# A decoder layer on one core: cross attention rewritten as one stream of slots

## The chip, the cores and the metric

One Trainium2 chip, one of its cores. The metric is device microseconds of one execution of the whole program, the median of several runs; the profile is one further execution, taken by the hardware profiler.

## What is computed

A pre-norm decoder layer over 16 batches of 256 rows of width 512, in fp32: differential self attention, cross attention to a context, and a mixture of experts, each added to its input. The change lies in the second:

```python
x = x + attn(layernorm(x), ...)
# cross attention: q = layernorm(x), k = v = context, each (16, 256, 512)
qh = q.reshape(b * 8, 32, 512); kh, vh likewise     # a head is 32 of the 256 rows
qk = einsum('bdm,bdn->bmn', qh, kh) / sqrt(32)      # 512 x 512 scores of each head
ret = einsum('bmn,bcn->bcm', softmax(qk, -1), vh)
x = x + ret.reshape(b, 256, 512)
x = x + ffn(layernorm(x), ...)                      # router logits, 8 experts, a shared one
```

## The kernel before, in words

The program has three stages after one another: `differential_attention`, `cross_attention`, `mlp`. Cross attention works on one batch (256 rows) at a time, on all engines, with semaphores written out by hand; nothing plans the order but the order in which each engine's block is written.

Of a batch, every score is computed twice. **Scores by query** (`c_m`, L1512, 32 of them, 128 queries x 512 keys, one bank of PSUM each) serve only to find each query's maximum: VectorE reduces each bank to a column of `c_mx` (L1382). When all 32 are there, VectorE negates them and splits them in two parts (`negate`, L1390 and L1392), TensorE turns them (`turn_max`), ScalarE copies them out (`max_out`, L1236), and SyncE writes them as rows 96 and 97 beneath the stacked queries `c_q_st` (`place_max`, L1059). **Scores by key** (`c_e`, L1557, again 32) read those rows, so that they come out with the maximum subtracted; ScalarE takes their exponential (`c_probs`, L1298). Four of them are a quad, and there are eight quads to a batch. For each quad TensorE then sums the values (`sum_values`, `c_o`, L1571) and the probabilities (`sum_probs`, `c_l`, L1579), each over four quads in one bank; after quads 3 and 7 ScalarE copies both sums out (`weighted_values`, L1243 and L1244), VectorE inverts (L1399), GpSimd multiplies and adds the residual (L1176, L1178). That gives x2, whose statistics, normalised rows `c_x3n` (L1271), transposes (`turn_x2`), high and low parts (L1257, L1405) and router logits follow.

The operands of both kinds of scores are stacks of high and low parts in fp32r: ScalarE rounds (L1217 for queries, L1221 for the context), GpSimd subtracts (L1164, L1166), and SyncE copies the parts into `c_q_st` and `c_k_st` with 24 DMAs of 128 KB a batch (`stack`, L1051). There are three slots of stacks.

Eight banks of PSUM: two for `c_t` (all transposes and the logits), two for `c_m`, two for `c_e`, one each for `c_o` and `c_l`.

In step b (one pass of `for b in range(B)`) each engine works through quads 0 to 7 of batch b; the scores by query of batch b + 1 are strewn among them by the list `BEATS = [3, 4, 5, 5, 4, 4, 7, 0]`, rows are loaded for batch b + 2, and the tail of batch b - 1 is finished. Quad 0's scores by key are the first thing in a step, ahead of it come the maxima's way to the stack and all of the step before. A prologue computes all scores by query of batch 0 alone.

ScalarE's queue also issues DMAs that prepare the third stage: `arrange_piece` (L125, L127) twice for each of 40 pieces, three pieces a step, `fill_piece` (L136) eight times, and `clear_rows` (L1275), 3.3 MB each, in the first six steps.

Of the kernel before, what the change touches and what calls it, by code (L numbers as in the profile page):

```python
# [138 lines left out]
PREPARED = 16 * (2 * len(expert_pieces()) + E + SLOTS_IN)  # L139
# [789 lines left out]
def cross_attention(nc, x1, context, router, ident, x2, x3, xt, logits_out, weights, w_exp, x_sorted, prepared):  # L929

    M_ITEMS, E_ITEMS, QUAD_ITEMS = 32, 32, 8
    PSLOTS = 4
    BEATS = [3, 4, 5, 5, 4, 4, 7, 0]
    with ExitStack() as ctx:
# [30 lines left out]
        mx = sb("mx", [P, XHEADS * XC], F32)  # L965
# [13 lines left out]
        t_ps = [ps(f"t{i}") for i in range(2)]  # L979
        m_ps = [ps(f"m{i}") for i in range(2)]  # L980
# [3 lines left out]
        consts, fills, gw_step = sem("consts"), sem("fills"), sem("gw_step")  # L984
# [7 lines left out]
        t_full = [sem(f"t_full{i}") for i in range(2)]  # L992
        t_free = [sem(f"t_free{i}") for i in range(2)]
        m_full = [sem(f"m_full{i}") for i in range(2)]
        m_free = [sem(f"m_free{i}") for i in range(2)]
# [12 lines left out]
        def steps(eng, prologue, step, epilogue):  # L1008

            T = Ring(2)
            prologue(T)
            for b in range(B):
                step(T, b, b % 3, b // 3, older=b >= 2, prev=b >= 1, nxt=b + 1 < B, after=b + 2 < B)
            epilogue(T)

        def later(slot, use, n):

            return (slot + n) % 3, use + (slot + n) // 3
# [4 lines left out]
        def _(sp):  # L1026
            sp.dma_start(idf[:], ident).then_inc(consts, 16)
            sp.dma_start(flat(gw_raw[:]), router).then_inc(consts, 16)
# [3 lines left out]
            def load(n):  # L1032
# [4 lines left out]
                sp.wait_ge(lo_ready, n * 2 + 2)  # L1037
# [3 lines left out]
            def stack(n, slot, which):  # L1041


                st, hi, lo, order = ((q_st, qh, ql, (0, 1, 0)), (k_st, kh, kl, (0, 0, 1)))[which]
                if which == 0:
                    sp.wait_ge(st_used, n + 1)
                    sp.sem_inc(passed, 1)
                sp.wait_ge(lo_ready, n * 2 + which + 3)
# [4 lines left out]

            def place_max(T, slot):

                s, u = T.take()
                sp.wait_ge(t_free[s], u + 2)
                for pt in range(2):
                    sp.dma_start(q_st[96 + pt:97 + pt, slot, :, :].bitcast(F32),  # L1059
                                 nm_t[32 * pt:32 * pt + 32, :].bitcast(F32)).then_inc(nm_placed, 16)  # L1060
# [6 lines left out]
            def store_xt(T, n):  # L1067
                for _ in range(2):
                    s, u = T.take()
                    sp.wait_ge(t_free[s], u + 2)  # L1070
                    sp.sem_inc(passed, 1)
                sp.dma_start(rows(xt[0], n), flat(tr_hi[:]).bitcast(F32)).then_inc(xt_stored, 16)
                sp.dma_start(rows(xt[1], n), flat(tr_lo[:]).bitcast(F32)).then_inc(xt_stored, 16)
                T.skip(1)
# [6 lines left out]
            def store_logits(T, n):  # L1081
                s, u = T.take()
                sp.wait_ge(t_free[s], u + 2)
# [3 lines left out]
            def prologue(T):  # L1087
                load(0)
                stack(0, 0, 0)
                stack(0, 0, 1)  # L1090
                for _ in range(2):
                    s, u = T.take()
                    sp.wait_ge(t_free[s], u + 2)
                load(1)
                stack(1, 1, 0)
                stack(1, 1, 1)
                T.skip(2)
                place_max(T, 0)

            def step(T, b, slot, use, older=True, prev=True, nxt=True, after=True):  # L1100
                if after:
                    load(b + 2)
                if prev:
                    store_x2(b - 1)
                for t in range(NT):
# [10 lines left out]
                if after:  # L1116
                    T.skip(2)
# [1238 lines left out]
```

## Time and profile before

| | |
|---|---|
| median of 3 runs | 3455.82 us (3438.89 to 3457.29) |
| the profiled execution | 3445.72 us, its span 3443.6 us |
| TensorE busy | 3127.0 us, 91% of the span |
| VectorE, ScalarE, GpSimd busy | 2074.9, 1652.5, 681.5 us |
| granted TensorE clock, mean | 0.96 |
| cross attention, from its first DMA to its last | 1294 to 2161 us of the span |

A stretch of the program has rows of its own: instructions in order of time with the idle time before each and who ended it, busy time of each engine in a given stretch, and sums of waits by who waited for whom. A matmul's duration is a latency: matmuls overlap, and what one costs is the distance from its start to the next one's start.

### The profile page before, as it was taken

Reading aid. Unit: us, or ns where it says so; the run is one execution under the profiler, and the core shown is the slowest. Engines: PE = TensorE matmul, PEld = TensorE weight load, DVE = VectorE, ACT = ScalarE, POOL = GpSimd, SP = SyncE. Lnnn points to the kernel's source line nnn. Section 1 sums busy time; section 2 is a strip of 40 time slices with the busy share of each in tenths; the row PEclk is TensorE's granted clock in tenths of the full one; section 3 lists DMA queues with packets and bytes.
Section 4 is the critical chain, followed back from the end, with each engine's and each line's share of the span. In section 5 each row is a group of like instructions: output and inputs, shape, how many; then the busy total and the mean of one; then the engine's idle time right before and its main releaser. Section 6 shows DMA issues by size and latency. Waiting matters only on the chain. (4 is left out here: it accounts for less than half of the span.)

```text
span 3443.6 us, 54208 instructions
## 1 busy us (share of the span) xinstructions
PE 3127.0 (91%) x20386; PEld 2148.2 (62%) x20386; DVE 2074.9 (60%) x3376; ACT 1652.5 (48%) x2781; POOL 681.5 (20%) x767
## 2 busy tenths in 40 slices
PE   4999999999999983888888887699999999999999
PEld 3666666666666641333333332588899999988887
DVE  3776776776777643666666664444566666555544
ACT  2455555555555541455555554333466666533332
POOL 1222222222222202222222211163000000011100
PEclk8999999999999995899999999899999999999999
DMA  4334434433433404777765551687366666676642
GB/s 108 61 74 83 79 68 85 80 68 76 83 75 71 79 26 121 228 226 230 198 181 167 149 155 64 228 318 248 145 240 241 246 238 248 232 257 208 213 154 74
DMA packets 288280, 527.06 MB, mean 153 GB/s; under 512 B 70408, under 2 KB 154120, under 8 KB 282904
## 3 DMA queue, kind: packets, MB, share of 16 engines
q1 hardware_dynamic: 217672, 356.46, 38.2%
q0 software_dynamic: 18416, 128.86, 10.2%
q10 hardware_dynamic: 51936, 38.28, 3.6%
q8 instruction: 167, 2.74, 0.3%
q14 instruction: 89, 0.73, 0.1%
HBM read 294.82 MB, written 130.55 MB: 124 GB/s over the span
## 5 line engine op out<-in xcount | busy, mean ns | idle before, releaser
L552 ACT ACTIVATE d_probs<-d_e 128x512 f32<-128x512 f32 x768 | 417.3, 596 | 422.4 <-PE d_e L825 280.0
L673 DVE TENSOR_REDUCE d_mx<-d_m 128x2 f32<-128x512 f32 (+1 forms) x768 | 493.3, 684 | 163.0 <-PE d_m L858 162.0
L2026 DVE TENSOR_TENSOR f_w_lo<-f_raw,f_w_hi 128x1536 fp32r<-128x1536 f32 (+1 forms) x205 | 350.0, 1707 | 271.2 <-ACT f_w_hi L1972 271.1
L1382 DVE TENSOR_REDUCE c_mx<-c_m 128x1 f32<-128x512 f32 x512 | 329.0, 679 | 191.4 <-PE c_m L1512 191.3
L1298 ACT ACTIVATE c_probs<-c_e 128x512 f32<-128x512 f32 x512 | 289.7, 599 | 212.0 <-PE c_e L1557 196.1
L2219 PE MATMUL f_bank<-f_xh,f_w_hi 128*128 128x512 f32 (+2 forms) x1640 | 341.5, 330 | 22.6 <-DVE f_w_lo L2026 20.3
L1972 ACT CAST f_w_hi<-f_raw 128x1536 fp32r<-128x1536 f32 (+1 forms) x205 | 295.6, 1442 | 125.1 <-PE f_bank L2237 111.4
L2219 PE MATMUL f_bank<-f_xh,f_w_lo 128*128 128x512 f32 (+2 forms) x1640 | 338.7, 329 | 0.0
L2219 PE MATMUL f_bank<-f_xl,f_w_hi 128*128 128x512 f32 (+2 forms) x1640 | 338.3, 328 | 0.0
L2219 PEld LDWEIGHTS f_bank<-f_xh,f_w_hi 128*128 128x128 f32 (+1 forms) x1640 | 263.1, 184 | 56.8 <-issue 23.0
L1512 PE MATMUL c_m<-c_k_st,c_q_st 96*128 96x512 f32 x512 | 251.3, 497 | 28.7 <-DVE c_mx L1382 20.7
L2219 PEld LDWEIGHTS f_bank<-f_xh,f_w_lo 128*128 128x128 f32 (+1 forms) x1640 | 259.1, 185 | 27.7
L2219 PEld LDWEIGHTS f_bank<-f_xl,f_w_hi 128*128 128x128 f32 (+1 forms) x1640 | 259.0, 185 | 27.7
L1557 PE MATMUL c_e<-c_q_st,c_k_st 98*128 98x512 f32 x512 | 222.7, 448 | 55.6 <-ACT c_probs L1298 28.9
L2001 ACT CAST f_h_hi<-f_h 128x512 fp32r<-128x512 f32 (+2 forms) x205 | 102.3, 499 | 332.7 <-DVE f_h L2175 332.7
L2237 PE MATMUL f_bank<-f_w_hi,f_h_hi 128*128 128x512 f32 (+1 forms) x586 | 229.5, 392 | 1.5 <-DVE f_acc L2049 1.5
L2237 PE MATMUL f_bank<-f_w_lo,f_h_hi 128*128 128x512 f32 (+1 forms) x586 | 229.2, 391 | 0.0
L2237 PE MATMUL f_bank<-f_w_hi,f_h_lo 128*128 128x512 f32 (+1 forms) x586 | 228.2, 389 | 0.0
L1512 PEld LDWEIGHTS c_m<-c_k_st,c_q_st 96*128 96x128 f32 x512 | 101.8, 199 | 197.9 <-DVE c_mx L1382 134.6
L811 PE MATMUL d_e<-d_q_st,d_k_st 50*128 50x512 f32 x768 | 193.8, 499 | 32.1 <-ACT d_probs L552 30.1
L847 PE MATMUL d_m<-d_k_st,d_q_st 48*128 48x128 f32 (+1 forms) x2048 | 203.0, 296 | 11.1 <-DVE d_mx L673 7.7
L877 PE MATMUL d_o<-d_probs,d_v_sb 128*32 128x512 f32 x1536 | 210.2, 621 | 0.0
(195 smaller groups left out, 4894.2 us busy)
## 6 DMA issues: line engine op xcount, KB each, us to landing
f_raw<-weights_in SPq DMA_DIRECT2D x88, 768.0 KB, 5.3
d_q_st<-d_q_tr SPq DMA_DIRECT2D x128, 256.0 KB, 5.6
x_sorted_scratch<-c_zrow ACTq DMA_DIRECT2D x6, 3328.0 KB, 11.2
f_rows_in<-x_sorted_scratch SPq DMA_DIRECT2D x78, 256.0 KB, 3.1
y_sorted_scratch<-f_acc SPq DMA_DIRECT2D x78, 256.0 KB, 2.4
d_x_sb<-x_in SPq DMA_DIRECT2D x64, 256.0 KB, 4.6
d_q_st<-d_q_tr SPq DMA_DIRECT2D x128, 128.0 KB, 5.3
c_q_st<-c_qh SPq DMA_DIRECT2D x128, 128.0 KB, 3.4
```

The lines of the kernel that those rows point to most:

```text
L552: a.activation(probs[:, g % PSLOTS, gi, :], e_ps[e % 2][:], ACT.Exp, scale=HD ** -0.5).then_inc(e_free[e % 2], 1)
L673: v.tensor_reduce(mx[:, h % 2, br, first:first + count, t], m_ps[slot][:].rearrange("p (a k) -> p a k", a=count), AX_X, ALU.max).then_inc( ...
L847: mm(m_ps[banks_[br][0]][:, a * n:a * n + n], q_st[lo:hi, s, first + a, t * P:t * P + P], k_st[lo:hi, par, half * HALF_G + gi, 0:n], start ...
L877: ins = mm(o_ps[to:to + 32, :], v_sb[:, h // 2 % SLOTS, kt, h % 2 * HALF_G + 2 * gp + g2, :], probs[:, g % PSLOTS, 2 * g2 + br, :], start= ...
L1298: a.activation(probs[:, ps_, j, :], e_ps[s][:], ACT.Exp, scale=XROWS ** -0.5).then_inc(e_free[s], 1)
L1382: v.tensor_reduce(mx[:, i:i + 1], m_ps[s][:], AX_X, ALU.max).then_inc(m_free[s], 1)
L1512: mm(m_ps[s][:], q_st[0:96, slot, h, c * P:c * P + P], k_st[0:96, slot, h, :], start=True, stop=True).then_inc(m_full[s], 1)
L1557: mm(e_ps[s][:], k_st[0:98, slot, 4 * t + j, c * P:c * P + P], q_st[0:98, slot, 4 * t + j, :], start=True, stop=True).then_inc(e_full[s], 1)
L1972: a.copy(w_of(w_hi, u), raw_of(u)).then_inc(w_hi_done, 1)
L2026: v.tensor_tensor(w_of(w_lo, u), raw_of(u), w_of(w_hi, u).bitcast(F32), ALU.subtract).then_inc(w_lo_done, 1)
L2219: ins = mm(dst, w[:, col:col + u.width], x[:, at % 2, c, 0:u.tokens], start=(m == 0), stop=(m == len(parts) - 1))
L2237: ins = mm(y_of(u.kind, u.n, t)[:], part[0:u.width, s, t * P:t * P + P], w[0:u.width, at:at + D], start=(u.first and m == 0), stop=(u.last ...
```

## The change

Cross attention becomes one stream of slots: every engine runs `for b in range(-3, B + 2): for q in range(8): step(b, q)`, with no prologue and no epilogue; a step with nothing alive does nothing. What it does in a slot (b, q):

- TensorE: four scores by query and four by key in alternation, with the sums of values of quad q between the second and third pair, then the sums of probabilities; then at most one turn (transposes or logits). The scores by key are those of the quad after q, so quad 0 of batch b + 1 stands in slot 7 of b. The scores by query of batch n begin in slot 5 of step n - 2 and end in slot 4 of step n - 1 (`EARLY = 3`); `BEATS` is gone.
- PSUM: three banks for `c_m` instead of two, one for `c_t` instead of two; the order of the uses of both is computed once (`PLACE`).
- VectorE: two maxima, one other piece of work, two maxima. `c_mx` has two buffers, the reciprocals go in quarters of 128 columns instead of halves of 256. The maxima are negated in slot 5.
- ScalarE: two exponentials, the copies out of PSUM, two exponentials, then rounding and normalising. Both `c_t` copies of a pair stand in different slots.
- The tail of a batch (x3n's turn, parts, logits) is spread from slot 6 of the next step to slot 4 of the one after that.
- SyncE: the context's stack goes first and the queries' second, both in slot 0; rows are loaded three batches ahead.
- The DMAs of `arrange_piece` and `fill_piece` are issued by GpSimd instead of ScalarE; `clear_rows` stays with ScalarE.

```diff
-    M_ITEMS, E_ITEMS, QUAD_ITEMS = 32, 32, 8
-    BEATS = [3, 4, 5, 5, 4, 4, 7, 0]
+    M_ITEMS, QS, BEAT, EARLY = 32, 8, 4, 3
+    M_BANKS = 3
+    PSLOTS, AHEAD = 4, 3
...
-        t_ps = [ps(f"t{i}") for i in range(2)]
-        m_ps = [ps(f"m{i}") for i in range(2)]
+        t_ps = ps("t")
+        m_ps = [ps(f"m{i}") for i in range(M_BANKS)]
...
+        def steps(step):
+            for b in range(-AHEAD, B + 2):
+                for q in range(QS):
+                    step(b, q)
...
+        def scores_in(b, q):
+            n, first = (b + 1, BEAT * (q + EARLY)) if q < QS - EARLY else (b + 2, BEAT * (q - QS + EARLY))
+            return [(n, i) for i in range(first, first + BEAT)] if live(n) else []
...
 # SyncE
+            def step(b, q):
+                if q == 0 and live(b + 2):
+                    stack(b + 2, 1)
+                    stack(b + 2, 0)
+                if q == 1 and live(b - 2):
+                    store_xt(b - 2)
+                if q == 2 and b >= -2 and live(b + 3):
+                    load_context(b + 3)
...
+                if q == 5 and live(b + 1):
+                    place_max(b + 1)
...
+                if q == 7 and live(b + 4):
+                    load_rows(b + 4)
 # GpSimd
+                if q == 3 and live(b - 1):
+                    residual(b - 1, 1)
...
+                if live(b) and q in (0, 2, 5):
+                    arrange_piece(pool, 3 * b + (0, 2, 5).index(q), weights, w_exp, prepared)
...
+                if q == 6 and live(b + 3):
+                    context_lo_part(b + 3)
+                if q == 7 and live(b + 3):
+                    query_lo_part(b + 3)
 # ScalarE
+            def step(b, q):
+                g = quad_after(b, q)
+                if g is not None:
+                    exponentials(g, (0, 1))
+                if q == 0 and live(b - 1):
+                    weighted_values(b - 1, 1)
+                if q == 4 and live(b):
+                    weighted_values(b, 0)
+                if q in (1, 2) and live(b + 2):
+                    context_out(b + 2, q - 1)
...
+                if g is not None:
+                    exponentials(g, (2, 3))
...
+                if q == 5 and live(b + 1):
+                    max_out(b + 1)
+                if q == 5 and live(b - 1):
+                    normalise_x2(b - 1)
+                if q == 5 and live(b + 3):
+                    context_hi_part(b + 3)
+                if q == 7 and live(b + 3):
+                    query_hi_part(b + 3)
 # VectorE
+            def step(b, q):
+                scores = scores_in(b, q)
+                maxima(scores[:2])
+                if q == 5 and live(b + 1):
+                    negate(b + 1)
...
+                if q == 4 and live(b - 1):
+                    x2_statistics(b - 1)
...
+                if q == 7 and live(b + 3):
+                    x1_normalise(b + 3)
+                maxima(scores[2:])
 # TensorE
+            def step(b, q):
+                g, scores = quad_after(b, q), scores_in(b, q)
+                for j in range(4):
+                    if j == 2 and q == 5 and live(b + 1):
+                        turn_max(b + 1)
+                    if j == 2 and live(b):
+                        sum_values(QS * b + q)
+                    if scores:
+                        score_by_query(*scores[j])
+                    if g is not None:
+                        score_by_key(g, j)
+                if live(b):
+                    sum_probs(QS * b + q)
+                if q in (0, 1) and live(b + 2):
+                    context_turned(b + 2, q)
...
```

How the order of the instructions moves, at the two places that matter below. TensorE before, from the last quads of a step over its end into the next step (a name stands for out <- operands; `c_nm` are the negated maxima, `c_ctx_sb` the context's rows):

```order
L1512 MATMUL c_m<-c_k_st,c_q_st 128x512
L1571 MATMUL c_o<-c_probs,c_vt 32x512 x4
L1512 MATMUL c_m<-c_k_st,c_q_st 128x512 x2
L1579 MATMUL c_l<-c_probs,c_ones 32x512 x4
L1495 MATMUL c_t<-c_idf,c_ctx_sb 128x128 x8
L1495 MATMUL c_t<-c_idf,c_nm 128x128
L1571 MATMUL c_o<-c_probs,c_vt 32x512 x4
L1579 MATMUL c_l<-c_probs,c_ones 32x512 x4
L1557 MATMUL c_e<-c_q_st,c_k_st 128x512 x4
```

TensorE after, slot 5 of a step, in which the maxima of the next batch are turned:

```order
L1460 MATMUL c_m<-c_k_st,c_q_st 128x512
L1470 MATMUL c_e<-c_q_st,c_k_st 128x512
L1460 MATMUL c_m<-c_k_st,c_q_st 128x512
L1470 MATMUL c_e<-c_q_st,c_k_st 128x512
L1443 MATMUL c_t<-c_idf,c_nm 128x128
L1484 MATMUL c_o<-c_probs,c_vt 32x512 x4
L1460 MATMUL c_m<-c_k_st,c_q_st 128x512
L1470 MATMUL c_e<-c_q_st,c_k_st 128x512
L1460 MATMUL c_m<-c_k_st,c_q_st 128x512
L1470 MATMUL c_e<-c_q_st,c_k_st 128x512
L1496 MATMUL c_l<-c_probs,c_ones 32x512 x4
```

Before, the turn of the maxima stands two sums ahead of the scores by key that need it; after, two whole slots lie between (those of slots 5 and 6), and scores by query of the batch after next stand on both sides of it.

ScalarE after, from slot 5 of a step to slot 0 of the next (`c_e` is read in twos; x6 runs over slot borders):

```order
L1282 ACTIVATE c_probs<-c_e 128x512 x6
L1250 CAST c_nm_t<-c_t 64x128
L1288 ACTIVATE c_x3n<-c_x_sb,c_shift,c_rstd 128x512 x2
L1238 CAST c_kh<-c_ctx_sb 128x1024
L1282 ACTIVATE c_probs<-c_e 128x512 x6
L1264 CAST c_tr_hi<-c_t 128x512
L1282 ACTIVATE c_probs<-c_e 128x512 x2
L1231 CAST c_qh<-c_xn 128x1024
L1282 ACTIVATE c_probs<-c_e 128x512 x2
L1257 COPY c_o_sb<-c_o 128x512
L1258 COPY c_l_sb<-c_l 128x512
L1264 CAST c_tr_hi<-c_t 128x512
```

Before, the copies of the sums stood ahead of a whole quad of exponentials, and the two roundings and the normalising stood behind quads 2 and 3; now three of these stand together behind slot 5's exponentials, and the copies of the second sums stand behind the first two exponentials of slot 0.

## Rows read from the trace of the kernel before

**Rows 1.** The page's first line.
```profile
span 3443.6 us, 54208 instructions
```

**Rows 2.** SyncE in order of time (start, duration, queue, line): maxima placed, first and last batch; last logits stored.
```profile
1367.37 1.20 SPq L1059 DMA_DIRECT2D c_q_st<-c_nm_t  x2
...
2099.58 1.14 SPq L1059 DMA_DIRECT2D c_q_st<-c_nm_t  x2
...
2160.74 0.32 SPq L1085 DMA_DIRECT2D logits_scratch<-c_lg  x1
```

**Rows 3.** Stretches: length, busy time (instructions) of each engine, clock, DMA share, GB/s.
```profile
1567.00:1616.00 49.00, 41.55 (x220) 17.51 (x221) 32.83 (x51) 26.44 (x47) 12.10 (x12) 0.97 0.79 232
...
1910.00:1960.00 50.00, 43.34 (x225) 18.33 (x226) 33.91 (x53) 28.63 (x52) 12.09 (x12) 0.96 0.63 177
```

**Rows 4.** Waits of weight loads, 1370 to 2140 us: total, times, longest.
```profile
PEld c_m L1512 <- DVE c_mx L1382: 119.1, 225, 1.6
...
PEld c_e L1557 <- ACT c_probs L1298: 70.0, 126, 2.4
...
PEld c_e L1557 <- DMA c_q_st<-c_nm_t: 40.6, 16, 5.0
```

**Rows 5.** TensorE in order of time, in the step that begins at 1612 us and the next.
```profile
1646.46 0.74 PE L1532 MATMUL c_t<-c_tr_hi,c_gw 128*128 128x256 f32 x4
...
1647.50 0.39 PE L1512 MATMUL c_m<-c_k_st,c_q_st 96*128 96x512 f32 x1
1647.73 0.39 PE L1557 MATMUL c_e<-c_q_st,c_k_st 98*128 98x512 f32 x1
...
1649.94 1.06 PE L1571 MATMUL c_o<-c_probs,c_vt 128*32 128x512 f32 x8
1650.83 1.04 PE L1579 MATMUL c_l<-c_probs,c_ones 128*32 128x512 f32 x8
1651.80 0.31 PE L1495 MATMUL c_t<-c_idf,c_lg_t 32*128 32x32 f32 x2
...
1684.34 1.09 PE L1495 MATMUL c_t<-c_idf,c_x3n 128*128 128x128 f32 x8 [1.47 <-ACT c_x3n L1271]
```

**Rows 6.** VectorE in order of time, the same two steps.
```profile
1656.13 2.51 DVE L1382 TENSOR_REDUCE c_mx<-c_m 128x1 f32<-128x512 f32 x4
1658.68 0.37 DVE L1390 TENSOR_SCALAR c_nm<-c_mx 128x32 fp32r<-128x32 f32 x1
1659.08 0.19 DVE L1392 SCALAR_TENSOR_TENSOR c_nm<-c_mx,c_nm 128x32 fp32r<-128x32 f32 x1
...
1669.68 1.27 DVE L1355 BATCH_NORM_STATS2 c_stats<-c_x_sb 128x6 f32<-128x512 f32 x2
...
1675.95 0.99 DVE L1365 TENSOR_SCALAR c_xn<-c_x_sb,c_mv,c_rstd 128x512 f32<-128x512 f32 x2
```

**Rows 7.** ScalarE in order of time, the same two steps.
```profile
1641.08 0.59 ACT L1243 COPY c_o_sb<-c_o 128x512 f32<-128x512 f32 x1 [2.34 <-PE c_l L1579]
...
1648.21 2.43 ACT L1298 ACTIVATE c_probs<-c_e 128x512 f32<-128x512 f32 x4 [2.90 <-PE c_e L1557]
...
1680.47 1.04 ACT L1221 CAST c_kh<-c_ctx_sb 128x1024 fp32r<-128x1024 f32 x1
1682.76 1.52 ACT L1271 ACTIVATE c_x3n<-c_x_sb,c_shift,c_rstd 128x512 f32<-128x512 f32 x2 [1.25 <-POOL c_shift L1158]
```

**Rows 8.** SyncE issuing the queries' stack, with and without a clearing DMA beside it.
```profile
1439.53 5.89 SPq L1051 DMA_DIRECT2D c_q_st<-c_qh  x4
...
1685.01 2.62 SPq L1051 DMA_DIRECT2D c_q_st<-c_qh  x4
```

**Rows 9.** The page's DMA issues: KB each, median us from issue to landing.
```profile
c_q_st<-c_qh SPq DMA_DIRECT2D x128, 128.0 KB, 3.4
```

**Rows 10.** GpSimd's own DMA issues, whole span: busy us, mean ns, idle before.
```profile
L1934 POOL DMA_INDIRECT x_sorted_scratch<-f_rows_in,f_pos x64 | 69.9, 1092 | 19.5 <-issue 19.5
...
L1923 POOL DMA_DIRECT2D f_rows_in<-x_scratch x32 | 18.9, 589 | 94.8 <-DVE f_pos L2162 63.6 <-DMA x_sorted_scratch<-f_rows_in,f_pos 31.2
```

More of the change, by code:

```diff
@@ L1201, in _ @@
+            steps(step)
+            pool.wait_ge(prepared, PREPARED)
         @block.scalar
@@ L1203, in _ @@
             a = nc.scalar
-            act.wait_ge(consts, 32)
+            act.wait_ge(set_up, 32)
             act.wait_ge(fills, 6)
@@ L1341, in _ @@
+            steps(step)
+            act.wait_ge(set_up, 32 + 16 * SLOTS_IN)
         @block.vector
@@ L1477, in _ @@
+            steps(step)
         @block.tensor
@@ L1503, in context_turned @@
-            def context_turned(T, n):
-                pe.wait_ge(ctx_loaded, n * 32 + 32)
-                transposed_activation(T, ctx_sb)
-            def scores_by_query(M, first, count, slot):
-                for i in range(first, first + count):
-                    h, c = divmod(i, XC)
-                    s, u = M.take()
-                    pe.wait_ge(m_free[s], u + 1)
-                    mm(m_ps[s][:], q_st[0:96, slot, h, c * P:c * P + P], k_st[0:96, slot, h, :],
-                       start=True, stop=True).then_inc(m_full[s], 1)
@@ new lines, in sum_probs @@
+            def sum_probs(g):
+                n, q = divmod(g, QS)
+                t, c = divmod(q, XC)
+                if c == 0 and n * NT + t:
+                    pe.wait_ge(sums_out, (n * NT + t) * 2)
+                for j in range(4):
+                    ins = mm(l_ps[32 * j:32 * j + 32, :], ones[:], probs[:, g % PSLOTS, j, :],
+                             start=(c == 0), stop=(c == XC - 1))
+                    if q == QS - 2 and j == 0:
+                        ins.then_inc(st_used, 1)
+                ins.then_inc(p_free[g % PSLOTS], 1)
@@ L1620, in epilogue, with logits @@
-            def epilogue(T):
-                turn_x2(T, B - 1)
-                logits(T)
-                turn_logits(T)
-            steps(pe, prologue, step, epilogue)
+                transposed_activation("rows", n, j, x3n)
+            def logits(n):
+                pe.wait_ge(t_free, PLACE["logits", n, 0] + 1)
+                for k, (a, c) in enumerate([(a, c) for a in (tr_hi, tr_lo) for c in range(DC)]):
+                    ins = mm(t_ps[:, 0:S], gw[:, c, :], a[:, c, :], start=(k == 0), stop=(k == 2 * DC - 1))
+                ins.then_inc(t_full, 1)
@@ L1629 @@
+            steps(step)
 class Unit:
```

573 lines of the change are left out of this document (208 added, 365 removed).

## Prediction

> **What bounds the kernel now.** I read the page first [rows 1], then SyncE's issues in order of time to find how long a batch of cross attention takes, then the busy time of each engine in two such batches, then who waits for whom there, and last the three compute engines in order of time. A batch's maxima are placed once, so the placements are the clock of the stage: from the first to the last there are 15 steps in 2099.58 - 1367.37 = 732.2 us, 48.8 us each [rows 2]. In a stretch of that length no engine is full: VectorE is busy 33 to 34 us, ScalarE 26 to 29, GpSimd 12.1, and the DMA engines 0.79 of the time (39 us) in the first six steps, which also clear rows, and 0.63 (31 us) later [rows 3]. TensorE shows 42 to 43 us, but its durations overlap, so I count it by starts: a score follows the one before it after 0.23 us, the sums of values hold the array 0.89 us and those of probabilities 0.97 us [rows 5]. A quad is thus 8 x 0.235 + 1.86 = 3.74 us, eight are 29.9. The turns add 1.04 (logits, from their start to the next score), twice 1.09 at most (x3n, context) and twice 0.3 (logits and maxima turned): 3.8 [rows 5]. TensorE needs **33.7 us of 48.8**. The other 15 are waits between engines: its weight loads wait 119.1 us for a maximum, 70.0 for an exponential and 40.6 for the placed maxima over the stage [rows 4]. So the stage is bound by the order in which three engines with 28 to 34 us of work meet, not by any of them, and a better order can win at most about 15 us a step.
>
> **What goes, what stays.** Nothing is computed less: the same scores, maxima, exponentials, sums and turns. The waits for a maximum came from bursts (up to seven scores to a quad, two banks, inverses of a half in between); four scores to a slot, three banks and inverses in quarters take most of them away, since VectorE's slot is four maxima (2.51 us [rows 6]) and 0.8 to 2.3 us of other work beside TensorE's 3.74 and more. The wait for the placed maxima goes where quad 0 stands in slot 7 and the maxima are negated in slot 5: more than one slot lies between, over 4 us, and the old wait was at most 5.0, 40.6 / 16 = 2.5 on average [rows 4]. What takes the place of these waits I work out slot by slot. A matmul's result meets its reader 0.48 us after its start (the score at 1647.73, its exponential at 1648.21 [rows 5, 7]); two exponentials take 1.2 us (2.43 / 4 each [rows 7]).
>
> Slot 4: the bank of sums must be copied out before new sums of values, and the copy stands behind two exponentials: 0.7 + 1.2 + 0.6 = 2.5 us into the slot [rows 7], where TensorE is ready after four scores, 0.95. **1.5 us.**
> Slot 0: the same, but later, for ScalarE comes with the queries' rounding behind it. VectorE in slot 7 takes two maxima, a low part that waits for ScalarE's third piece, and normalises (0.99 [rows 6]), to about 4.1 us; the rounding, like the context's 1.04 [rows 7], ends at 5.15, and slot 7 is 3.74 + 0.4 long. ScalarE starts slot 0's exponentials at 1.0 instead of 0.7. **1.8 us.**
> Slot 5: VectorE takes two maxima and negates (1658.68 to 1659.27, 0.6 [rows 6]); the second score is reduced at 1.7, so the turn of the maxima can start at 2.4 instead of 0.95, and all that follows in TensorE's queue waits with it. **1.4 us.** Behind slot 4's statistics (1.27 us and their merging [rows 6]) VectorE has caught up by then, since TensorE itself waited in slot 4.
> Slot 6: behind slot 5's exponentials ScalarE copies the turned maxima out (a small piece, taken as 0.3), normalises x2 (1.52) and rounds the context (1.04 [rows 7]), 2.8 us, and slot 6's exponentials start that much late; the third score by key needs the first one's bank, at 3.6 instead of 2.05. **1.5 us.**
> Slots 1, 2, 3 and 7 have no such meeting: VectorE's 4.2 us at most stands beside TensorE's 4.0 to 4.8.
> The sum is 33.7 + 6.2 = **40.0 us a step**.
>
> **Priced at nothing, and their covers.** The stacks: SyncE starts them when the queries' normalising is over and the next rows are loaded, about 1 us into slot 0; 24 issues at 2.62 / 4 = 0.655 us [rows 8] are 15.7, the last lands 3.4 us later [rows 9], at 20 us, and slot 5 begins at 6.0 + 4.2 + 4.8 + 4.0 + 5.2 = 24 us. The cover is 4 us. Where a clearing DMA runs beside it, four issues took 5.89 instead of 2.62 us [rows 8], 3.3 more, and the six clearing steps need 39 us of DMA time in 40: I charge 1.5 us to each of them, between nothing (the clearing comes in slot 2, near the stack's end) and 5. One bank for the turns: each turn's reader runs in the following slot, so the bank is free a slot ahead; if the copy were late, a turn of up to 1.1 us would wait at a slot's end. The x3n tail spread over nine slots holds up nobody, as its stores are waited for only a step later. ScalarE no longer issues six DMAs a step; it has slack anyway.
>
> The DMAs moved to GpSimd are an operation that the trace of before does not show there. The nearest rows are its own issues, 0.59 us for a plain one of 128 rows of 2 KB and 1.09 for a gathered one [rows 10]. A piece is one copy of 1024 short rows (128 x 8) and one of up to 128. Priced by issues it is 1.2 us, priced by rows at 1.09 / 128 it is 1152 x 8.5 ns = 9.8 us. Three a step make 4 to 29 us, and with its 12.1 [rows 3] GpSimd would hold 16 to 41 of 40 us. I take the plain row per row, 1152 x 4.6 ns = 5.3 us, 28 us in all: hidden, because GpSimd's next work (the residual, the low parts) waits for VectorE and ScalarE longer than that.
>
> **The sum.** 15 steps x 40.0 + 6 x 1.5 = 609 us against 732.2: 123 less. The ends: the scores of batch 0 run on three banks at VectorE's pace, 32 x 0.63 = 20 us [rows 6], and the last step loses one wait for the placement; I take 8 us, between 0 and 15. Together 131 us: from the profiled execution's 3445.7 us that is **3315 us**. The median of the runs lies 10 us above that execution; I put half of that on and say 3320. A measurement of this kernel can tell about 0.5% (17 us) from no change.
>
> **The rivals.**
> The DMA engines set the pace. For it speaks that they are at 0.79 in steps of 48.8 us, so a step of 40 needs 0.97, and that four stack issues already stretch there [rows 3, 8]; against it, that ten steps need only 31 us. If the stack misses slot 5 by about 4 us in each step, a step is 44 and the time 3315 + 60 = 3375 us. The Trainium skill says in "DMA: Bandwidth & Descriptors", section "Issuing engines are not separate DMA queues", that DMAs started by ScalarE, SyncE and GpSimd run on the same 16 engines and interleave; by that, the move to GpSimd frees no bandwidth, and the stretched issues beside a clearing DMA of another queue agree. Chance 0.20.
> The waits are shorter than I make them (VectorE runs ahead in slot 5, ScalarE's tails overlap a TensorE wait that I count anyway): 37 us a step, 3315 - 45 = 3270 us. For it speaks that I added the four waits as though none covered another. Chance 0.18.
> GpSimd becomes the bound, and the kernel slower. The stacks need its low parts, and the maxima need the stacks. The point is (48.8 - 12.1) / 3 = 12.2 us a piece; the price by gathered rows, 9.8, is below it, twice that price, 19.6, would make a step 12.1 + 59 = 71 us for the 13 steps with pieces: 3445.7 + 13 x 22 = 3730 us. Against it speaks that nothing in the rows costs 17 ns a row. Chance 0.07. The Trainium skill gives a reason for it in the same page, section "SWDGE vs HWDGE vs iDMA": of a DMA issued by GpSimd a software loop computes the descriptors, one pair for each piece moved, where ScalarE's are made by hardware. Rows 10 show only long rows, so no row here prices short ones.
> The order wins nothing: VectorE's 33 us and TensorE's 33.7 take turns instead of running side by side, because each slot has a point where one waits for the other, and a step stays near 48 us; 3430 to 3450 us. Against it, three banks let VectorE lag by three scores. Chance 0.05.
>
> **The numbers.** My forecast, 38 to 42 us a step, has 0.50 and gives 3285 to 3345. With the first two rivals, 0.88 are faster; the fourth is no change, 0.05; the third slower, 0.07. The range reaches from a step of 36.5 us (3262) to one of 45 (3390): **3260 to 3395**, which leaves out the last two rivals and some of the tails.
>
> **What will show it.** The placements of maxima after one another should stand 40 us apart (42 in the first six); TensorE's waits should be in slots 0, 4, 5 and 6 by 1.4 to 1.8 us each, named by the copy of the sums, the negated maxima and the exponentials; the wait for the placed maxima should be gone; the stacks should land before slot 5. Wrong would be: weight loads of scores by query waiting for a stack's DMA, GpSimd busy over 35 us a step, or placements 45 us apart and more without either, which would mean that maxima and exponentials hold each other up in the slots that I priced at nothing.

## The result, and the profile after

| | before | after |
|---|---|---|
| median (lowest to highest), 4 runs each | 3453.94 us (3438.89 to 3457.29) | 3329.42 us (3328.65 to 3334.24) |
| ratio of the two, 95% interval | | 0.9644 (0.9627 to 0.9661) |
| profiled execution | 3445.72 us | 3329.83 us |
| mean step, first to last placement | 48.8 us | 41.4 us |

The time fell by 3.6%, and by 115.9 us from one profiled execution to the other. First the page of after, its first lines (busy time, share of the span, instructions):

```profile
span 3328.0 us, 54476 instructions
...
PE 3060.0 (92%) x20386; PEld 2132.5 (64%) x20386; DVE 2069.7 (62%) x3440; ACT 1633.0 (49%) x2781; POOL 743.5 (22%) x855
```

The engines do what they did; only GpSimd has more. Then SyncE of after in order of time: the maxima placed for the first and the last batch, and the last logits stored, which answer to [rows 2]:

```profile
1362.63 1.21 SPq L1089 DMA_DIRECT2D c_q_st<-c_nm_t  x2
...
1982.98 1.14 SPq L1089 DMA_DIRECT2D c_q_st<-c_nm_t  x2
...
2044.37 0.32 SPq L1111 DMA_DIRECT2D logits_scratch<-c_lg  x1
```

Fifteen steps take 1982.98 - 1362.63 = 620.4 us where they took 732.2: 111.9 of the 115.9 us lie here and 4.0 at the ends. From the last placement to the last logits nothing changed, 61.4 us against 61.2. One after another the steps are 37.3, 38.8, 42.5, 45.6, 41.9, 41.3, 43.7, then 41.3 six times with one 42.8 among them, and 38.3. So a whole, undisturbed step is **41.3 us**. Two steps by engine, a clearing and an undisturbed one, against [rows 3] (length, busy time of PE, PEld, DVE, ACT, POOL, clock, DMA share, GB/s):

```profile
1481.00:1527.00 46.00, 40.16 (x227) 16.82 (x219) 32.61 (x55) 25.68 (x50) 16.51 (x18) 0.94 0.89 279
1736.00:1778.00 42.00, 38.24 (x228) 16.37 (x221) 32.33 (x55) 25.68 (x50) 17.08 (x19) 1.00 0.68 190
```

GpSimd is at 17 of 42 us, far from a bound. Who waits for whom is the view that shows where the time came from. All waits of TensorE's weight loads in cross attention, after (1365.26 to 2023.40 us; total, times, longest; "issue" is a gap that no semaphore explains). The stretch is cut like that of [rows 4]: from 2.6 us behind the first placement to 40.4 us behind the last.

```profile
PEld c_m L1460 <- issue: 128.8, 150, 1.7
PEld c_t L1443 <- issue: 60.4, 72, 0.8
PEld c_o L1484 <- ACT c_o_sb L1257: 52.6, 31, 1.9
PEld c_l L1496 <- issue: 46.5, 129, 0.7
PEld c_o L1484 <- issue: 30.4, 84, 0.7
PEld c_e L1470 <- ACT c_probs L1282: 21.2, 40, 1.4
PEld c_t L1443 <- DVE c_nm L1384: 21.1, 14, 1.5
PEld c_t L1516 <- issue: 11.7, 14, 0.8
PEld c_m L1460 <- DMA c_q_st<-c_qh: 6.5, 3, 2.5
PEld c_e L1470 <- issue: 3.5, 3, 1.5
PEld c_e L1470 <- DMA c_q_st<-c_nm_t: 1.2, 2, 0.9
PEld c_m L1460 <- DVE c_mx L1373: 0.3, 1, 0.3
```

The same view of before (1370 to 2140 us), the rows that [rows 4] left out:

```profile
PEld c_l L1579 <- issue: 73.1, 209, 0.7
...
PEld c_m L1512 <- issue: 57.2, 63, 1.7
...
PEld c_o L1571 <- issue: 39.0, 114, 0.7
PEld c_t L1495 <- ACT c_x3n L1271: 34.8, 15, 2.7
PEld c_t L1495 <- issue: 32.6, 43, 0.8
PEld c_t L1532 <- issue: 16.4, 15, 1.7
PEld c_e L1557 <- issue: 3.0, 3, 1.3
PEld c_t L1495 <- DVE c_nm L1392: 1.3, 1, 1.3
```

Added up, this is the ledger of the change. Waits with a name were 265.8 us (119.1 + 70.0 + 40.6 of [rows 4], 34.8 and 1.3 here) and are 102.9: 163 less. Those for a maximum, for the placed maxima and for x3n are gone or nearly so; new are those for the copy of the sums (52.6) and nearly all of those for the negated maxima (21.1). The gaps called issue were 221.3 and are 281.3: 60 more, most of it at the first score by query behind a sum (57.2 to 128.8). In all 487.1 became 384.2, **103 us less, where the fifteen steps lost 112**. The rows that name a wait promised 163; more than a third of that was given back in rows that name nothing. The 9 us left over are no waits of weight loads. TensorE's mean granted clock from the first to the last placement was 0.94 before and is 0.98, which goes the right way, but how much of the 9 us it makes is not shown.

TensorE of after in order of time, in an undisturbed step (slot 7 from 1741.67, slot 0 from 1746.30), shows where gaps of that kind arise:

```profile
1739.36 0.50 PE L1470 MATMUL c_e<-c_q_st,c_k_st 98*128 98x512 f32 x1 [0.21 <-ACT c_probs L1282]
...
1741.67 0.48 PE L1460 MATMUL c_m<-c_k_st,c_q_st 96*128 96x512 f32 x1
...
1742.45 0.39 PE L1470 MATMUL c_e<-c_q_st,c_k_st 98*128 98x512 f32 x1
1742.77 1.06 PE L1484 MATMUL c_o<-c_probs,c_vt 128*32 128x512 f32 x8
1743.77 0.50 PE L1460 MATMUL c_m<-c_k_st,c_q_st 96*128 96x512 f32 x1
1744.11 0.40 PE L1470 MATMUL c_e<-c_q_st,c_k_st 98*128 98x512 f32 x1
1744.34 0.40 PE L1460 MATMUL c_m<-c_k_st,c_q_st 96*128 96x512 f32 x1
1744.57 0.39 PE L1470 MATMUL c_e<-c_q_st,c_k_st 98*128 98x512 f32 x1
1744.89 1.06 PE L1496 MATMUL c_l<-c_probs,c_ones 128*32 128x512 f32 x8
1745.89 0.66 PE L1443 MATMUL c_t<-c_idf,c_x3n 128*128 128x128 f32 x4
1746.30 0.48 PE L1460 MATMUL c_m<-c_k_st,c_q_st 96*128 96x512 f32 x1
...
1748.73 1.06 PE L1484 MATMUL c_o<-c_probs,c_vt 128*32 128x512 f32 x8 [1.24 <-ACT c_o_sb L1257]
```

The sums of values use 32 columns of the array for each of four heads, the scores all 128. A score behind sums starts 1.00 us after them (1742.77 to 1743.77) where sums behind sums come after 0.89 [rows 5]; the next score comes 0.34 later instead of 0.23; and sums start 0.32 behind the last score instead of 0.23. A change there and back costs 0.11 + 0.11 + 0.09 = 0.3 us. Before, both sums of a quad stood together in five quads of eight, and in quads 2, 3 and 6 scores by query stood between them, so it was paid 11 times a step; with values between the second and third pair it is paid 16 times. Five more at 0.3 us are, as an estimate from these rows, 1.5 us a step or 23 us in fifteen steps: only a part of the 60. Gaps that a named wait had covered before are a likely other part (see two banks below); their share was not measured. The Trainium skill says in "TensorEngine Tiling (Array Packing)", section "Key Properties", that changing the tiling mode drains TensorE; by that a price here was to be expected, and these rows agree with it. Slots without a wait are 4.25 us (slot 1: 1752.27 to 1756.93, less 0.41 for a turn).

ScalarE in the same step, where the copy that slot 0's sums wait for stands behind two exponentials:

```profile
1745.71 1.05 ACT L1231 CAST c_qh<-c_xn 128x1024 fp32r<-128x1024 f32 x1
1747.11 1.08 ACT L1282 ACTIVATE c_probs<-c_e 128x512 f32<-128x512 f32 x2 [0.35 <-PE c_e L1470]
1748.08 0.59 ACT L1257 COPY c_o_sb<-c_o 128x512 f32<-128x512 f32 x1
```

SyncE in order of time: the last stack issue of the queries, with a clearing DMA beside it and without (compare [rows 8]):

```profile
1506.49 6.58 SPq L1082 DMA_DIRECT2D c_q_st<-c_qh  x4
...
1746.62 5.37 SPq L1082 DMA_DIRECT2D c_k_st<-c_kh  x8
...
1760.07 2.53 SPq L1082 DMA_DIRECT2D c_q_st<-c_qh  x4
```

An issue of this stack lands later than in [rows 9], by the DMA issues of after (KB each, median us from issue to landing):

```profile
c_q_st<-c_qh SPq DMA_DIRECT2D x128, 128.0 KB, 4.5
```

Undisturbed, the stack is issued by 1762.6 and, with these 4.5 us, landed by about 1767; slot 5 starts at 1772.2, so 5 us are left. With the clearing DMA, issued by ScalarE at 1505.95, it misses slot 5 (TensorE in order of time):

```profile
1519.48 0.50 PE L1460 MATMUL c_m<-c_k_st,c_q_st 96*128 96x512 f32 x1 [1.60 <-DMA c_q_st<-c_qh]
```

Last, GpSimd's new DMA issues by line (1290 to 2060 us; busy us, mean ns), beside [rows 10]:

```profile
L125 POOL DMA_DIRECT2D w_exp_scratch<-weights_in x40 | 36.1, 904 | 3.0 <-issue 3.0
...
L127 POOL DMA_DIRECT2D w_exp_scratch<-weights_in x40 | 21.3, 533 | 0.0
```

A piece is 0.90 + 0.53 = 1.44 us, 4.3 a step.

At the start of the stage, the scores of batch 0 begin 7.8 us earlier than before (the first at 1332.54 instead of 1340.30, of which 1.3 lie ahead of the stage's first load), but from there to the first placement it takes 30.1 us instead of 27.1. The scores of batch 1 stand ahead of the turn of batch 0's maxima, and TensorE waits for their stack:

```profile
1359.34 1.22 PE L1460 MATMUL c_m<-c_k_st,c_q_st 96*128 96x512 f32 x2 [4.28 <-DMA c_q_st<-c_qh]
```

### The profile page after: what moved, and what is told of

Same layout as the page of the kernel before. It is cut to its first block and busy times, and to the rows that moved or that the text cites. A ratio compares the mean times of both kernels' runs of the same rounds, so it can differ in the third digit from the quotient of the medians.

```text
span 3328.0 us, 54476 instructions
## 1 busy us (share of the span) xinstructions
PE 3060.0 (92%) x20386; PEld 2132.5 (64%) x20386; DVE 2069.7 (62%) x3440; ACT 1633.0 (49%) x2781; POOL 743.5 (22%) x855
## 3 DMA queue, kind: packets, MB, share of 16 engines
q0 software_dynamic: 24176, 146.69, 12.5%
q10 hardware_dynamic: 10080, 20.45, 1.6%
## 5 line engine op out<-in xcount | busy, mean ns | idle before, releaser
L1282 ACT ACTIVATE c_probs<-c_e 128x512 f32<-128x512 f32 x512 | 278.3, 594 | 267.6 <-PE c_e L1470 267.4
L2140 PE MATMUL f_bank<-f_xh,f_w_hi 128*128 128x512 f32 (+2 forms) x1640 | 341.8, 331 | 22.9 <-DVE f_w_lo L1947 21.2
L2140 PEld LDWEIGHTS f_bank<-f_xh,f_w_hi 128*128 128x128 f32 (+1 forms) x1640 | 263.4, 184 | 57.2 <-issue 23.2
L1460 PE MATMUL c_m<-c_k_st,c_q_st 96*128 96x512 f32 x512 | 236.2, 473 | 27.5 <-DMA c_q_st<-c_qh 25.4
L1460 PEld LDWEIGHTS c_m<-c_k_st,c_q_st 96*128 96x128 f32 x512 | 102.1, 201 | 181.3 <-issue 128.8
L1470 PE MATMUL c_e<-c_q_st,c_k_st 98*128 98x512 f32 x512 | 206.9, 410 | 4.1 <-ACT c_probs L1282 3.5
```

The source lines that it names most:

```text
L1282: a.activation(probs[:, g % PSLOTS, j, :], e_ps[e % 2][:], ACT.Exp, scale=XROWS ** -0.5).then_inc(e_free[e % 2], 1)
L1460: mm(m_ps[s][:], q_st[0:96, n % 3, h, c * P:c * P + P], k_st[0:96, n % 3, h, :], start=True, stop=True).then_inc(m_full[s], 1)
L1470: mm(e_ps[e % 2][:], k_st[0:98, n % 3, 4 * t + j, c * P:c * P + P], q_st[0:98, n % 3, 4 * t + j, :], start=True, stop=True).then_inc(e_ful ...
L2140: ins = mm(dst, w[:, col:col + u.width], x[:, at % 2, c, 0:u.tokens], start=(m == 0), stop=(m == len(parts) - 1))
```

## The experiments

Ratios are to the kernel before on the same chip (after: 0.9644, 0.9627 to 0.9661); differences in us to after are between medians from different chips. "Steps" are the undisturbed ones. The first load of cross attention lies between 1303 and 1310 us of the span in these runs, so where two runs are close, the steps say more than the whole time.

**Where the sums of values stand.** All behind the fourth pair, together with the sums of probabilities:

```diff
-                    if j == 2 and live(b):
-                        sum_values(QS * b + q)
...
                 if live(b):
+                    sum_values(QS * b + q)
                     sum_probs(QS * b + q)
```

> The sums of values stand behind the fourth pair of scores in every slot, next to the sums of probabilities. My theory: in the changed kernel a slot costs as much with the sums apart (each change from scores to sums and back costs TensorE about 0.3 us, twice a slot) as it would with the sums together and the third score by key waiting 0.5 us for the first exponential, as it did before; but in slots 0 and 4 the copy of the old sums is then done before the sums of values come up, so the waits of 1.24 us there go. 16 x 2 us less: about 3300 us. Rival: the place between the second and third pair is what hides the exponentials; without it six slots lose 0.5 us each, 48 us in all, against 32 won: about 3345 us.

Measured: 3322.33 us, 0.9628 (0.9608 to 0.9648), not told from after, and neither the 3300 of the theory nor the 3345 of the rival. Steps are 38.6 instead of 41.3, but steps 2 to 6 are 43 to 48. The wait for the copy is gone, one change of tiling is saved in each slot, and in its place the third score by key waits for an exponential (1370 to 1980 us):

```profile
PEld c_e L1470 <- ACT c_probs L1282: 75.6, 209, 1.0
PEld c_m L1460 <- DMA c_q_st<-c_qh: 30.4, 6, 7.0
```

A slot without another wait has 4.2 to 4.3 us without its turn, 4.25 in after. So in the slot itself the place between the pairs neither wins nor loses: what sums cover there is about what the change of tiling costs. It loses in slots 0 and 4, as the next run shows.

The same in slots 0 and 4 alone:

```diff
-                    if j == 2 and live(b):
+                    if j == 2 and q not in (0, 4) and live(b):
...
                 if live(b):
+                    if q in (0, 4):
+                        sum_values(QS * b + q)
                     sum_probs(QS * b + q)
```

> Only in slots 0 and 4 do the sums of values stand behind the fourth pair. My theory: the two waits of 1.24 us a step for the copy of the sums go nearly whole, 2.0 us a step and 31 us in all: about 3298 us. Rival: the exponentials are late in these slots anyway (ScalarE copies two sums between them), so that the third score by key takes over the wait: 3325 to 3330 us.

Measured: 3315.07 us, 0.9598 (0.958 to 0.9616). Steps 39.0, 2.3 shorter, and the wait for the copy fell from 48.7 to 8.8 us (1370 to 1980 us): the two waits of 1.24 us are the copy behind two exponentials, and no more. The whole gain is 14 us and not the 31 expected, for steps 3 and 4 are 45: weight loads wait 19.0 us for stacks in the six steps that clear rows.

**The turn of the maxima** behind the fourth pair of slot 5 instead of the second:

```diff
-                    if j == 2 and q == 5 and live(b + 1):
-                        turn_max(b + 1)
...
+                if q == 5 and live(b + 1):
+                    turn_max(b + 1)
                 if live(b):
                     sum_probs(QS * b + q)
```

> The negated maxima are turned behind the fourth pair of slot 5 instead of between the second and third. My theory: the wait of 1.06 us a step for VectorE goes and nothing takes its place, because the maxima are needed only in slot 7: 16 us less, about 3313 us. Rival: the maxima are placed 1 us later than their stack row can bear, and the first score by key of slot 7 waits for them: 3325 to 3335 us.

Measured: 3316.20 us, 0.9600 (0.9581 to 0.9619). Steps 39.9 (some 41.5): slot 5's wait of 1.06 us was on the path, as expected.

**Both edits together.**

> Both: sums of values behind the fourth pair in slots 0 and 4, turn of the maxima behind the fourth pair of slot 5. My theory: the gains add up to 47 us: about 3282 us. Rival: VectorE with 32 us of work a step, or the stacks, which land about 4 us ahead of slot 5, become what the step waits for, and it stays above 3300 us.

Measured: 3295.21 us, 0.9530 (0.951 to 0.955). Steps 37.6 = 41.3 - 2.3 - 1.4, so the two add up in the undisturbed step. In the whole they win 34 us and not 47: steps 3 to 6 are 44.1, 44.9, 44.1 and 41.8, for the stacks come late (1360 to 1960 us):

```profile
PEld c_m L1460 <- DMA c_q_st<-c_qh: 34.2, 7, 8.0
```

**The third bank for scores by query**, `M_BANKS = 2`:

> The changed kernel with two banks for scores by query instead of three; the eighth bank lies idle. My theory: the third bank lets VectorE do up to 1.7 us of other work between two maxima; with two, the first and second scores of a slot wait for the maxima of the third and fourth of the slot before, 0.2 to 0.5 us in most slots: 1 to 3 us a step, 3345 to 3375 us. Rival: the strewing of four scores to a slot alone does it, and the third bank is worth nothing: about 3329 us.

Measured: 3336.18 us, 0.9665 (0.9646 to 0.9684), 7 us above after and not told from it. Weight loads wait 69.5 us for a maximum again, and yet steps are 41.4; TensorE itself waits half a microsecond (1370 to 1980 us):

```profile
PEld c_m L1460 <- DVE c_mx L1373: 69.5, 93, 0.9
...
PE c_m L1460 <- DVE c_mx L1373: 0.5, 3, 0.2
```

The waits stand in the gaps that a change of tiling leaves anyway: named waits of weight loads in the equal stretch are 167.1 us, 64 more than in after, issue gaps 220.4, 61 less. So the rival holds as far as these runs can tell. The first maxima are placed at 1367.93 instead of 1362.63, but the stage's first load already comes 3.9 us later; from the first score to the placement it is 31.5 us instead of 30.1, so the third bank is worth at most some 1.4 us in the fill of batch 0.

**Both sums between the second and third pair**, so that the tiling changes once:

```diff
                     if j == 2 and live(b):
                         sum_values(QS * b + q)
+                        sum_probs(QS * b + q)
...
-                if live(b):
-                    sum_probs(QS * b + q)
```

> The sums of probabilities stand right behind the sums of values, both between the second and third pair; the signal that frees a stack for new rows comes one slot later, for the last scores by key of a batch then follow it. My theory: TensorE pays the change from scores to sums and back once a slot instead of twice, 0.3 us less, but the first scores by key of the next slot then meet their banks too early and wait 0.3 to 0.5 us: within 15 us of 3329. Rival: the exponentials are fast enough and only the change costs: 2.4 us a step less, about 3293 us.

Measured: 3328.95 us, 0.9656 (0.9636 to 0.9676), the same, as expected. Late in the stage steps alternate between 40.1 and 41.8. In the step of 40.1, 1.2 us are saved, though the wait for the copy in slot 0 grew from 1.24 to 1.78 us, so eight changes of tiling fewer are worth that and 0.5, somewhat less than the 2.4 of the rows above; in the other a matmul group of sums that follows a wait of 1.24 us takes 1.93 instead of 1.06 us, and the granted clock there is 0.57 (1809 to 1813 us).

**The DMAs that arrange weights back on ScalarE** (`fill_piece` likewise):

```diff
-                if live(b) and q in (0, 2, 5):
-                    arrange_piece(pool, 3 * b + (0, 2, 5).index(q), weights, w_exp, prepared)
...
+                if live(b) and q in (0, 2, 5):
+                    arrange_piece(act, 3 * b + (0, 2, 5).index(q), weights, w_exp, prepared)
```

> The arranging and filling DMAs go back to ScalarE's queue, behind the exponentials of slots 0, 2, 5 (and 3 for filling). My theory: two issues hold ScalarE 1.2 us and, when the DMA engines are full, up to 3 us; in slots 0, 2 and 3 it has that much slack, in slot 5 its tail already delays slot 6, so that 1 to 2 us a step come on top in 14 steps: 3345 to 3355 us. Rival: as ScalarE has 17 us of slack a step, nothing: about 3329 us.

Measured: 3349.08 us, 0.9701 (0.9681 to 0.972), 20 us slower than after, as expected. Steps 42.2, the earlier ones up to 44.8; scores by key wait for exponentials (1369.92 to 2045.10 us) where after has 21.2:

```profile
PEld c_e L1470 <- ACT c_probs L1278: 32.9, 38, 2.5
```

ScalarE is idle for more than a third of a step and still has no room at one of the three places. Behind slot 5's exponentials the issues push its tail back, and the third score by key of slot 6 waits 1.07 us (at 1800.03) where after has 0.21: the 0.9 us by which the step grew. Behind the issues of slots 0 and 2 it is idle for 1.43 and 1.99 us before its next exponentials.

**The clearing of rows in slot 5** instead of slot 2, behind the stacks: `if q == 5 and 0 <= b < SLOTS_IN`.

> The six DMAs that clear rows are issued in slot 5 instead of slot 2 of the first six steps, when the stacks have landed. My theory: they stretch the queries' stack past slot 5, which costs the three steps from 1439 to 1569 us some 6 us in all with the low clock behind it: about 3322 us. Rival: the DMA engines are near full in these steps wherever the clearing stands, and it delays the placing of the maxima instead: 3329 us or more.

Measured: 3343.48 us, 0.9693 (0.9676 to 0.9711), 14 us slower (17 by the ratios). My theory, that the first steps become like the others, fell, and the rival holds: steps 2 to 7 are 43 to 45. The stack is in time, but the clearing DMA is issued 0.8 us ahead of the placement, which now lands late in six steps (1370 to 1990 us):

```profile
PEld c_e L1470 <- DMA c_q_st<-c_nm_t: 13.2, 6, 2.9
```

**Both late, and the same clearing in 13 parts instead of 6, in slot 6,** behind the placement:

```diff
-SLOTS_IN = 6
+SLOTS_IN = 13
...
-                if q == 2 and 0 <= b < SLOTS_IN:
+                if q == 6 and 0 <= b < SLOTS_IN:
```

> The version with both late places, and the clearing of rows cut into 13 DMAs of 1.5 MB instead of 6 of 3.3 MB, one a step, issued in slot 6. My theory: its undisturbed steps take 37.6 us and its first six 42 on average, only because a clearing DMA of 9 us of DMA time stretches the stack of the same step; half of it, after the placing and ahead of the next stack, fits into each step: 15 x 38 us, some 25 us less than 3295, about 3270 us. Rival: at 37.6 us a step the DMA engines need 31 us without clearing and 35 with a half; as they are idle only while nothing is ready to be moved, every step gives some back and it stays near 3295 us.

Measured: **3263.49 us** (3263.13 to 3266.53), 0.9457 (0.9445 to 0.947): 66 us below after, the fastest of all. This is near the 3270 expected. Twelve of its steps are 37.6, at a DMA share of 0.87 to 0.91, and the weight loads' waits for DMAs are 5.7 us in the whole stage (4.8 of them one wait). The size of the DMA, its slot and the number of steps that it is spread over changed together; a 3.3 MB clearing in slot 6 was not tried, so which of the three did it is not shown.

**The cover of the placement** cut by one slot: maxima negated, turned, copied out and placed in slot 6, scores by query from slot 6 to slot 5, `EARLY = 2`:

```diff
-    M_ITEMS, QS, BEAT, EARLY = 32, 8, 4, 3
+    M_ITEMS, QS, BEAT, EARLY = 32, 8, 4, 2
...
-                if q == 5 and live(b + 1):
+                if q == 6 and live(b + 1):
                     place_max(b + 1)
```

> The changed kernel with the scores by query of a batch one slot later (they begin in slot 6 and end in slot 5), so that the maxima are negated, turned, copied and placed in slot 6 instead of 5 and quad 0 in slot 7 comes right behind. My theory: much of what the change won is this cover; without it the first score by key of slot 7 waits about 3 us for the placed maxima and the x3n turn at the end of slot 6 waits 1 us for the one c_t bank: 3 to 5 us a step, 3375 to 3405 us. Rival: the win came from the even strewing, and the placing takes less than a slot anyway: below 3345 us.

Measured: 3369.32 us, 0.9758 (0.9743 to 0.9773), 40 us slower. A little less than expected. Between the turn of the maxima, in the middle of slot 5, and quad 0 there is a slot and a half in after (not two whole ones), and half a slot here. Steps 44.6. The wait that the change had removed is back (1360 to 2060 us), nearly at the 40.6 of [rows 4]:

```profile
PEld c_e L1471 <- DMA c_q_st<-c_nm_t: 35.3, 16, 2.7
```

**Scores by query strewn unevenly**, 3, 4, 5, 5, 4, 4, 7 and 0 in slots 0 to 7, as in `BEATS`, all else as after:

```diff
+            counts = [4, 7, 0, 3, 4, 5, 5, 4]
+            n, k = (b + 1, q + EARLY) if q < QS - EARLY else (b + 2, q - QS + EARLY)
+            first = sum(counts[:k])
+            return [(n, i) for i in range(first, first + counts[k])] if live(n) else []
...
-                    if scores:
+                    if j < len(scores):
...
+                for at in scores[4:]:
+                    score_by_query(*at)
```

> The changed kernel with as many scores by query in each slot as the kernel before had in that quad (3, 4, 5, 5, 4, 4, 7, 0 in slots 0 to 7), those above four behind the fourth pair; all else as it is. My theory: the even strewing is the other part of the win; with seven in one slot VectorE needs over 6 us where TensorE needs 5, and in the slot with none it idles: 1 to 2 us a step, 3345 to 3360 us. Rival: three banks and 8 us of slack per step for VectorE even it out: within 10 us of 3329.

Measured: 3350.83 us, 0.9706 (0.9688 to 0.9725), 21 us slower, as expected: steps 42.3, the first ones up to 46.5.

**The ledger over the runs.** The sum of all waits of weight loads, in stretches cut like those above, against after, beside the time of the fifteen steps against after: one slot less of cover +34.5 and +40.2 us; uneven +18.6 and +17.3; arranging on ScalarE +13.5 and +17.0; clearing in slot 5 +9.0 and +9.6; two banks +3.3 and +2.1; turn late -14.0 and -15.3; values last in slots 0 and 4 -24.7 and -20.4; both late -31.8 and -26.4; both late with 13 clearings -62.6 and -63.8. The sum follows the steps within 6 us in these nine; its named part does not (two banks +64). It does not follow in the two runs in which both sums stand together in every slot: values last -22.1 and -11.3, both sums in the middle -30.7 and -4.1. There issue gaps fell by 82 and 63 us, while eight changes of tiling fewer are, at 0.3 us, 36 us in fifteen steps by estimate: a gap is not all time. The granted clock is lower in them too, 0.95 and 0.96 from the first to the last placement against 0.98, but one slot less of cover also has 0.96, so what part the clock has stays open.

## Why the prediction was right, and which of its steps were not

The forecast, 3320 us in a range of 3260 to 3395, stands 9 us below the measured 3329.42. The mechanism was right: no engine was the bound, only the order in which three of them met, and most of the waits could go. The step was forecast at 40.0 us and is 41.3. That small error is two larger ones that partly offset each other, so that the total came so near is in part luck.

- **TensorE's own part: 33.7 us forecast, 37.2 measured.** Eight slots at 4.25 are 34.0, turns 3.2. I took a quad at 3.74, with 0.235 us for each score, from starts between equal neighbours; the starts at a change of tiling were in the trace of before too, and I left them out. The change pays them twice a slot. This is the term that was mis-sized. It made the room look larger as well: with 11 such changes at 0.3 us, starts of 0.23 for a score and 0.89 for a sum and 3.2 for the turns, the step of before needed some 35.6 us of TensorE by this estimate, so 13 of its 48.8 us were waits and not 15.
- **The waits: 6.2 us forecast, 4.0 measured.** Slots 0, 4 and 5 were named rightly and each is behind the engine foretold: 1.24, 1.24 and 1.06 us against 1.8, 1.5 and 1.4. Slot 6 was wrong: 0.21 us, and 0.5 with what the slot needs more, instead of 1.5. I let ScalarE's tail behind slot 5 (2.5 us, 2.8 forecast) delay slot 6's exponentials by its full length, but slot 5's exponentials end at 1736.20, some 1.15 us before slot 6's could have started (two of them start 0.49 behind the first score by key in slot 1, and slot 6's first is at 1736.86). They start at 1738.71, 1.4 late. So the waits are shorter, as the second rival said, but they do not cover one another: with slot 5's wait gone (turn late) slot 6 takes 4.62 us without its turn instead of 4.74, and the gains of the two late edits add up. The rival did not win, as TensorE's own part ate what the shorter waits gave.
- **The reading of [rows 4].** I read weight loads' waits as time that could be had. Two banks show the same wait at 69.5 us with steps of 41.4: part of it lies in gaps that stay.
- **Clearing steps: +1.5 us each forecast.** They are the first six. Two of them, 37.3 and 38.8, are short, as less is alive; the other four, 42.5, 45.6, 41.9 and 41.3, lie 6.1 us together above 41.3, 1.5 each, as charged, between nothing and 4.3. The step of 43.7 behind them has another cause: TensorE's granted clock was 0.57 from 1644 to 1648 us, after a wait of 1.24 us, and a score by key waited 0.54 us for the placed maxima at 1616.37. One sign of being wrong did show in these steps: scores by query waited for a stack three times, 6.5 us of weight loads' waits in all.
- **The stacks: 4 us of cover forecast, 5 measured**, without a clearing beside them.
- **GpSimd: 5.3 us a piece forecast, 1.44 measured**, near the lower bound of 1.2, the price by issue. The third rival was far off: the point was 12.2. The reason that the Trainium skill gave for it ("DMA: Bandwidth & Descriptors", section "SWDGE vs HWDGE vs iDMA": a software loop computes the descriptors) is seen in no row here as a price per short row.
- **The ends: 8 us forecast, 4.0 measured,** and not for the reason given. The fill of batch 0 did not get shorter, 30.1 us from its first score to the placement against 27.1: the 32 scores took 22.5, near the 20 forecast, but the placement then waits behind the scores of batch 1, which I did not see. The gain is that the first score starts 7.8 us earlier; why was not tried alone. The last step lost nothing, 61.4 us against 61.2.
- **The first rival, DMA setting the pace,** is not what bounds after: steps of 41.3 run at a share of 0.68. It is true of the clearing steps in part, and more so as soon as the others are shorter: the kernel with both edits late waits 34.2 us for stacks, in seven waits that all lie before 1617 us, six of them in the steps that clear rows; it has none in its later steps of 37.6, at a share of 0.78. Spreading the same bytes took all but one of them away, at shares of 0.87 to 0.91, so the total is not the bound.

What gave the gain, by taking it away again: the placement's cover 40 us (40 in the fifteen steps), even strewing 21 (17), DMAs off ScalarE 20 (17), the third bank 7 (2), not told from nothing. They need not add up, and their sum, 88 us, leaves 36 of the 124 us between the medians open. The tail spread over slots, which ended the 34.8 us for x3n, and the reciprocals in quarters were not tried alone. The place of the sums of values, the last part of the change, gives about nothing in six slots and costs 2.3 us a step in the other two.

## What to carry to other kernels

Add up all waits of the engine that ends last, those without a name too, over the same part of the work before and after, and compare the sums with the time of that part: a named wait may stand in a gap that is paid anyway, and a removed one may come back as "issue". Price an engine's own part from starts in the order that it will have, with every change of shape between neighbours. Where urgent small DMAs and one bulk transfer share the DMA engines, try to split the bulk and put the parts just behind the urgent ones; here moving it whole to slot 5 only changed which of them was late.

## What the runs showed of the hardware that was not expected

- A change between 128-column and 32-column matmuls and back costs TensorE 0.3 us, as gaps that no semaphore explains.
- GpSimd issues a DMA of 1024 short rows in 0.90 us, against 0.53 for one of up to 128. The move took 41,856 packets from ScalarE's queue (51,936 to 10,080 on the page) and gave GpSimd's 5,760 (18,416 to 24,176) for the same bytes.
- A placement (two DMAs of 16 KB) issued 0.8 us behind a clearing DMA of 3.3 MB on another queue, held weight loads up to 2.9 us (TensorE was idle for 1.7 to 2.6) in each of six steps. The Trainium skill's "DMA: Bandwidth & Descriptors", section "Issuing engines are not separate DMA queues", has DMAs of different engines interleave on the same 16; the late placement agrees.
- After TensorE was idle for 1.60 us for a stack and for 1.06 for the negated maxima, the granted clock was 0.52 from 1521 to 1528 us, about the lower of its two levels (1.2 GHz): sums took 1.94 us where they take 1.06 at the upper one. In the undisturbed step it was 1.00. The waits of 1.24 us had this effect at 1643.58 and not at 1748.73 or 1727.75; what decides that, no run here shows.
